# The first attention's depooling: running counts by TensorE products in place of VectorE scans

### What is the reference?

```python
x = x + jnp.tanh(g_xattn[0]) * _L0_xattn_ref(ctx_2048, _layernorm(x, axis=-1), L0_xattn_b, itok_Bx1_68_817)
x = x + jnp.tanh(g_ffn[0]) * _L0_ffn_ref(_layernorm(x, axis=-1), ...)
x = x + jnp.tanh(g_xattn[1]) * _L1_xattn_ref(_layernorm(x, axis=-1), ctx_2048, mask_BxS2_if0, ...)
...
```

```python
bidx = jnp.cumsum(patch_lens, axis=1) - 1
boundary_mask = jnp.zeros((bsz, seqlen), dtype=jnp.int32)
boundary_mask = boundary_mask.at[jnp.arange(bsz)[:, None], bidx].set(1)
...
_, s = jax.lax.associative_scan(comb, (a_b, u), axis=1)
depool = s.reshape(bsz, plen, D_MODEL)
plug = jnp.clip(jnp.cumsum(boundary_mask, axis=1) - 1, 0, plen - 1)
depool_out = depool[jnp.arange(bsz)[:, None], plug]
```

### What was edited?

The count per place is made as a column and no longer as a row that is repeated on all partitions. PE multiplies each batch's `EQ` tile (as the stationary operand) with a column of ones, so that place l's count lands on partition l; the four counts are a 128 x 4 block in bank B. DVE caps them into a small tile `CN`. PE then multiplies, for each batch, the column of `CN` repeated 128 times (as the stationary operand) with the triangular constant `tri`; that gives the running count, on all partitions, in bank C. One DVE instruction takes the larger of it and 1 and compares with the partition's number plus one (`IOP1`, written once). The scans and the two instructions after them are gone, and `CB` with them.

```diff
 # pe, between pe_largest and pe_values
+            if 0 <= g < NGRP and part == 0:
+                for r in read_b:
+                    pe.wait_ge(*r)
+                pe.wait_ge(*sig("dep_eq")(g + 1))
+                for i in range(4):
+                    ins = pe.matmul(B[:, i:i + 1], self.EQ[:, 128 * i:128 * i + 128], K.cp("ones")[:, 0:1], start=True, stop=True)
+                ins.then_inc(sig("dep_count").sem, 1)
+                read_b = [sig("dep_cb")(g + 1)]
 # pe, after the second round of scores and pe_out
                 if part == 0:
-                    pe.wait_ge(*sig("dep_eq")(g + 1))
-                    pe.matmul(C, K.cp("ones"), self.EQ[:, :], start=True, stop=True).then_inc(sig("dep_count").sem, 1)
-                    read_c = [sig("dep_cb")(g + 1)]
+                    pe.wait_ge(*sig("dep_cb")(g + 1))
+                    for i in range(4):
+                        ins = pe.matmul(C[:, 128 * i:128 * i + 128], self.CN[:, i:i + 1].to_broadcast([128, 128]), K.cp("tri"),
+                                        start=True, stop=True)
+                    ins.then_inc(sig("dep_cum").sem, 1)
+                    read_c = [sig("dep_sc")(g + 1)]
 # dve, between the two maxima, ahead of dve_depool_stats
+                self.dve_depool_ends(g, B)
...
+    def dve_depool_ends(self, g, T):
+        dve.wait_ge(*sig("dep_count")(g + 1))
+        if g >= 1:
+            dve.wait_ge(*sig("dep_cum")(g))
+        dve.tensor_scalar(self.CN[:, :], T[:, 0:4], 1.0, None, ALU.min).then_inc(sig("dep_cb").sem, 1)
 # dve_depool_read, part 0
-            dve.wait_ge(*sig("dep_count")(g + 1))
-            dve.tensor_scalar(self.CB[:, :], T, 1.0, None, ALU.min).then_inc(sig("dep_cb").sem, 1)
+            dve.wait_ge(*sig("dep_cum")(g + 1))
+            if g >= 1:
+                dve.wait_ge(*sig("dep_sum")(g))
+            dve.tensor_scalar(self.SC[:, :], T, 1.0, self.IOP1[:, :], ALU.max, ALU.is_equal).then_inc(sig("dep_sc").sem, 1)
 # dve_depool, part 0
-            for b, c in cols:
-                ins = dve.tensor_tensor_scan(self.SC[:, c], K.cp("ones"), self.CB[:, c], 0.0, ALU.mult, ALU.add)
...
-            dve.tensor_scalar(self.SC[:, :], self.SC[:, :], -1.0, 0.0, ALU.add, ALU.max).then_inc(*dv.up())
...
-            dve.tensor_scalar(self.SC[:, :], self.SC[:, :], K.cp("iop"), None, ALU.is_equal).then_inc(sig("dep_sc").sem, 1)
```

### What did one profiled run look like?

One profiled execution on the slowest core, in us unless ns is written; L12 is line 12 of the kernel. 1 busy time (PEld: TensorE's weight loads), 2 busy tenths in 40 slices (PEclk: granted clock), 3 DMA queues, 4 the chain that ended last, 5 costly groups with the idle time before them and its releaser, 6 DMA issues.

```text
span 1042.3 us, 23859 instructions
## 1 busy us (share of the span) xinstructions
PE 900.6 (86%) x8571; PEld 721.7 (69%) x8571; DVE 663.2 (64%) x1737; ACT 436.5 (42%) x872; POOL 440.3 (42%) x722
## 2 busy tenths in 40 slices
PE   2878786999998999897898969999977989887898
PEld 2556575788886777675677748888856777766665
DVE  3777854686687665543465545756877888643665
ACT  0435533433343433241355225566524555555312
POOL 5454444453560446324676363637445453101100
PEclk9978955999999899998799559999999999999999
DMA  4411212122221410001223111122221110001362
GB/s 158 128 56 51 67 50 88 51 64 45 64 64 27 121 64 21 1 1 41 70 76 102 36 28 47 44 49 77 42 54 47 32 28 25 13 8 37 96 204 82
DMA packets 51887, 61.46 MB, mean 59 GB/s; under 512 B 7520, under 2 KB 36992, under 8 KB 51392
## 3 DMA queue, kind: packets, MB, share of 16 engines
q1 hardware_dynamic: 46352, 48.53, 15.5%
q0 software_dynamic: 4992, 10.23, 4.5%
q10 hardware_dynamic: 432, 1.18, 0.3%
HBM read 44.91 MB, written 9.24 MB: 52 GB/s over the span
## 4 chain that ended last, share of the span: by engine, by line
PE 61%; DVE 17%; issue 6%; ACT 5%; DMA 5%; POOL 3%; SPq 2%; POOLq 0%; DVEq 0%; ACTq 0%
PE banks L424 9%; DVE NM L494 6%; PE banks L432 5%; PE bank L186 4%; PE bank L445 4%; PE banks L175 3%; PE banks L177 3%; PE banks L176 3%; PE banks L1850 3%; PE bank L2234 3%; PE bank L2343 3%; PE banks L1851 2%; PE banks L1852 2%; PE banks L1853 2%; ACT EE L468 2%
## 5 line engine op out<-in xcount | busy, mean ns | idle before, releaser
L424 PE MATMUL banks<-KT,QT 31*128 31x128 f32 (+1 forms) x1280 | 148.3, 364 | 56.6 <-DVE NM L494 25.2
L494 DVE TENSOR_REDUCE NM<-banks 128x4 f32<-128x1024 f32 (+1 forms) x112 | 137.0, 1223 | 89.7 <-PE banks L424 88.4
L468 ACT ACTIVATE EE<-banks 128x1024 f32<-128x1024 f32 x112 | 114.9, 1026 | 136.0 <-PE banks L432 135.8
L424 PEld LDWEIGHTS banks<-KT,QT 31*128 31x128 f32 x1280 | 106.5, 213 | 89.9 <-DVE NM L494 38.5
L432 PE MATMUL banks<-QT,KT 32*128 32x128 f32 x1792 | 151.1, 310 | 3.1 <-ACT EE L468 2.8
L1781 POOL DMA_INDIRECT XG<-xn,SL x92 | 89.6, 974 | 96.8 <-PE bank L1820 76.6
L432 PEld LDWEIGHTS banks<-QT,KT 32*128 32x128 f32 x1792 | 124.6, 208 | 6.8 <-issue 3.1
L445 PE MATMUL bank<-EE,VV 128*32 128x128 f32 x1792 | 72.0, 297 | 0.1
L1921 ACT ACTIVATE ONE<-CP,EC 128x128 fp32r<-128x128 f32 x92 | 37.0, 402 | 72.1 <-PE bank L2153 52.1
L445 PEld LDWEIGHTS bank<-EE,VV 128*32 128x32 f32 x1792 | 48.4, 117 | 13.1 <-issue 6.8
L175 PE MATMUL banks<-HH,W1H 128*128 128x512 f32 x128 | 51.3, 401 | 4.9 <-DVE HH L2785 4.6
(11 more groups left out here) (434 smaller groups left out, 2423.6 us busy)
## 6 DMA issues: line engine op xcount, KB each, us to landing
RAW<-in_w SPq DMA_DIRECT2D x19, 512.0 KB, 3.8
CBS<-cw SPq DMA_DIRECT2D x32, 256.0 KB, 3.6
ys<-Y SPq DMA_DIRECT2D x92, 64.0 KB
CTX<-in_ctx SPq DMA_DIRECT2D x7, 512.0 KB, 5.7
RAW<-in_w SPq DMA_DIRECT2D x8, 352.0 KB, 3.2
KT<-in_keys SPq DMA_DIRECT2D x8, 256.0 KB, 3.1
KT<-KQ SPq DMA_DIRECT2D x32, 64.0 KB, 1.9
QT<-KQ SPq DMA_DIRECT2D x32, 64.0 KB, 1.9
```

What stands on the lines that cost most here:

```text
L424: ins = pe.matmul(out, self.QT[r, b1 % 4, 128 * g:128 * g + 128], moving(r, 128 * g), start=True, stop=True)
L468: act.activation(self.EE[:, b % 2, 2 * p:2 * p + 2, :].rearrange("p i k -> p (i k)"), self.K.SB[:, :], ACT.Exp).then_inc(sig("ee").sem, 1)
L494: dve.tensor_reduce(out, src, AX.X, ALU.max, negate=True).then_inc(sig("m1").sem, 1)
```

### How fast was the old version?

| quantity | value |
| --- | --- |
| device time, median of three runs | 1054.78 us (1053.67 to 1061.2) |
| span of the profiled execution, first to last instruction | 1042.3 us |
| what lies around the span, against the median | 12.5 us |
| PE busy | 900.6 us, 86% of the span |
| DVE busy | 663.2 us, 64% |
| ACT busy | 436.5 us, 42% |
| POOL busy | 440.3 us, 42% |
| mean granted TensorE clock | 0.918 |

### Did it help?

The kernel now needs 0.63% less time.

The changed kernel takes 1047.45 us (median of 14 runs, 1043.07 to 1056.2); the kernel before took 1055.84 us beside it (14 runs). The ratio is 0.9937, 95% interval 0.9908 to 0.9966: 0.6% or, by the ratio, 6.6 us faster (8.4 us by the medians), where 1.4% (14.4 us) was forecast. Two more comparisons gave 0.994 (0.9907 to 0.9973) and 0.993 (0.990 to 0.996). All three intervals lie under 1, so the kernel is faster, though by less than 1%, and about half of the forecast gain arrived.

A forecast was written before the change was run, and what follows sets the result against it. The first attention's waits alternate between PE's scores and DVE's maxima, with DVE's scans on that path. Gains of 2.75, 5.1, 4.9 and 1.65 us sum to 14.4, 7.55 by DVE and 6.85 by the clock: 1040.4 us, range 1034 to 1050.

The forecast's parts named there:

- Step 5's term: Step 5: next maxima come 2.25 us earlier without scans, less 0.14 for the cap, a gain of 2.1 us.
- rival C: The repeated column loads slowly in the four products after the second scores; at the upper bound 1076 us; chance 0.04.
- group 1: Step 5 and the scores behind it: 2.1 us by DVE's time and 3.0 by the clock, sum 5.1 us.
- group 0: Step 2 and what follows, at half clock: 1.2 us by DVE's time and 1.55 by the clock, sum 2.75.
- group 3: Step 11: next scores wait for a transfer, the maxima come 1.65 us earlier, no change of clock.
- groups 0 and 2: Behind steps 2 and 8: shorter PE idle time keeps the clock up, gaining 1.55 and 2.3 us.
- 6.85 us: Clock's share of the gain: half-clock stretches behind PE's pauses vanish, 1.55, 3.0 and 2.3 us in groups 0, 1, 2.
- A: The clock falls all the same, as PE still pauses twice each step; only 7.55 us won, 1047.2 us; chance 0.20.
- DVE's terms: Earlier maxima in steps 2, 5, 8 and 11: 1.2, 2.1, 2.6 and 1.65 us, 7.55 in all.
- B: DVE waits for the count between the two maxima in each step; 2.4 us won, 1052.4 us; chance 0.11.
- The base: Profiled span 1042.3 us less 14.4 gives 1027.9, plus 12.5 us taken to lie around it.
- step 11's 1.65 us: Group 3's gain: maxima at 107.7 us instead of 109.38, by DVE's time alone.

The follow-up runs named there:

- the fill: Kernel before plus sixteen extra PE transposes of a constant in the pauses of steps 3, 6 and 9; ratio 0.9954, 4.9 us faster.
- wide counts: Changed kernel with the counts' products 128 columns wide instead of one; ratios to the kernel before 0.9919, 0.9895 and 0.9914.

### Why was the prediction wrong, point by point?

**What was right.** The scans stood on the path: taking them out alone gives 10.2 us. Step 5's term, 2.1 us, measured 2.3 in all three profiles. The repeated column loads as fast as a full tile (0.89 us in the chain for L682 in step 5, 0.91 taken), so rival C is out. The comparison's second operation costs 0.07 us (0.75 against L839's 0.68), not a second pass.

**First failed step: the cover for the products.** "The products sit where PE waited 1.29 us for the maxima, which covers their 0.9": in group 1 that came out, but with nothing to spare. The end columns were to hold the products up for 0.2 us at most; they did so for 0.50 and 0.56 us in two of three profiles, the products ran 1.02 us, and the second scores follow the values without any idle time. Twice the products cost that step 2.1 us. In group 0, at half clock, the cover failed: the four products in the wide one's place gave nothing back (2.07 us, 2.08 before), and the scores of step 3 ended 0.9 to 1.0 us later than before, counted from step 2's first maxima, where the prediction let 0.15 us through (its own terms, 0.95 less 0.35, make 0.6). Of the 1.2 us there the table shows 0.3; without the products 1.1. In group 3 I had charged nothing and overlooked the wait for bank B, 0.97 us behind DVE's L1265 in all three profiles, although the order of instructions showed the new use of that bank.

At full clock, though, the products cost little: step 5 takes 6.1 us and step 8 6.2 in the third profile of the changed kernel, exactly as with the scans out alone. By time, one set costs 2.8 to 3.9 us with its cap and waits (the scans out alone win 10.2 us, the whole change 6.3 to 7.4, by ratios of different comparisons), 6.9 us in the kernel before, and 9.4 for a second set. By the table, the steps with products are 3.5 us longer on average than with the scans out alone: 0.8 in step 2, 2.0 in step 8 and 0.8 in step 11, and the last two only in profiles whose clock fell there.

**Second failed step: "PE's idle time before the next scores then falls from 2.66 to about 0.5 us, shorter than any wait behind which the clock fell. Then the 6.02 busy us at half clock take half"**, and its like in groups 0 and 2. The three falls that I had blamed on the pauses do belong to them: the fill takes them away. In all 18 profiles, between 30 and 115 us, each of 17 pauses of 2.45 us or more at full clock has a fall within it or at most 2.5 us behind it; of 48 pauses of 1.4 to 2.33 us, 10 do. What failed is the inverse, that without such a pause the clock stays up. Of the 33 falls in that stretch, 7 had no pause of even 1 us in the 4 us ahead, and these 7 all came within 3.7 us of the start of one-column products, which the change brings in. Others stand behind waits for a transfer, as in step 8, on which the forecast for the clock said nothing.

The size was wrong as well. I took 6.85 us from one execution. Against the mean of the two profiles of before, the three profiles after show gains of 1.0, -0.1 and 1.1 us in steps 3-4 (forecast 1.55), 0.9, 1.5 and 1.5 in 6-7 (3.0), and 1.2 each time in 9-10 (2.3): 3.2 us on average for 6.85. With the scans out alone, without the products, the same three places give 0.5, 1.5 and 1.2 us, again 3.2, so it was not the products that took the rest. Half of the busy time is too much where another wait takes over: in steps 9 and 10 the half-clock stretch is gone in all three profiles, but in step 10 PE now waits 1.42 us for the maxima, where it had no wait before. And the half-clock time moved as well as shrank: in the first profile to steps 8 and 11, which took 10.5 and 10.7 us against 6.2 and 8.4 with the scans out alone.

**Rivals.** A, only DVE's 7.55 us, gave 1047.2 us; the median is 1047.45. It is the nearest in size, but by luck: DVE's terms measured 0.3, 2.3, 2.2 and -0.3 us (means for steps 2, 5, 8 and 11), 4.5 in all and not 7.55, and the clock's 3.2 and not 0. (With the scans out alone the same steps give 1.1, 2.3, 4.1 and 0.5 us, some 8 in all, in step 8 with a share of the clock.) The rule beside it (the Trainium skill, "TensorE: Matmul & The Clock Gate", section "A second HAM failure mode: psum-queue depth-cycling", that short but frequent idle times between groups of matmuls make the clock swing) agrees with the swings shown here in so far as 7 of 33 falls had no pause of 1 us ahead; that short pauses bring them about no run here shows. I should have given the rival more than 0.20. B, the wait for the count, is seen in step 2 with 0.46 or 0.47 us in all three profiles, and in step 8 with 0.42 in the first alone, there with a late comparison behind it; it is a part of the first failed step.

**The base.** "12.5 us that lie around the span" was wrong: 1.3 us do. Since the sum was tied to the median this changed nothing in the forecast time, but it should have warned me that the execution was a rare one. Its rarity lay mostly in the later blocks, and in the first attention it was 2.3 us slower than the second profile.

**What stays open.** What sets the moment at which the clock falls. Long pauses and one-column products are each often followed by a fall. For the pauses the fill shows that one brings about the other. For the products it is a count over few profiles, five of six against none of four in step 11; by time the two kernels' intervals overlap. Why the tail stays at half clock with a busy PE is open too, as is where step 11's 1.65 us went: even with the scans out alone it gained only 0.5.

### What carries over to other kernels?

Taking work off the engine that times a step is worth only the distance to the next engine in that step; here moved work used up PE's slack in one round, and doubling it cost the whole gain. A pause covers new work only from the moment at which that work's own inputs are there, and as long as nothing behind it is late; check each bank or buffer it borrows for readers that are still at work. A gain that rests on the granted clock should be sized from several profiles, or by an experiment that fills the pause with useless work, before it is added to a sum; and a fall that goes at one place can come at another.

### What did the runs show of the hardware?

- Matmuls with one moving column are hardly cheaper than with 128: eight records on 128 x 128 stationary tiles took 0.95 to 1.07 us with one column and 1.06 to 1.16 with 128, at full clock; 1.71 and 1.91 at half clock.
- A stationary operand that repeats one column 128 times takes the same time as a full tile (1.05 against 1.06 us for eight records, L682 and L695).
- Sixteen useless transposes in each of three pauses made the kernel 4.9 us faster, and 16 in another place with wide counts made it no faster: the ratio went from 0.9914 to 0.995.
- In 28 to 36 us the row of stretches shows a granted clock of 1.00 while the matmuls have half-clock lengths (0.42 us a pair, 0.28 from 37 us on). The trace of the changed kernel has no record of the clock ahead of 36.6 us, and the row then reads 1.00; there the lengths count. In its second profile the first record is at 40.3 us, and behind the same wait of 0.69 us in step 3 the first scores took 0.58 us there and 0.38 in the first profile: the rise to full clock, too, comes at different moments in two executions.
